# Regrouping the cross attention's averages: both halves in the even unit, context columns around them

### What does this kernel compute?

```python
def _L1_xattn_ref(x, latents, gamma_x, beta_x, gamma_l, beta_l, Wq, Wkv, Wo):
    xn = layer_norm(x, gamma_x, beta_x)
    ln = layer_norm(latents, gamma_l, beta_l)
    q = (ln @ Wq).reshape(b, m, h, d)
    kv_x = xn @ Wkv
    ...
    k_x = rope_rotate_k(k_x)
    ...
    k = jnp.concatenate([k_x, k_l], axis=2)
    v = jnp.concatenate([v_x, v_l], axis=2)
    sim = jnp.einsum('bhid,bhjd->bhij', q, k)
    attn = jax.nn.softmax(sim, axis=-1)
    out = jnp.einsum('bhij,bhjd->bhid', attn, v)
    out = jnp.transpose(out, (0, 2, 1, 3)).reshape(b, m, INNER)
    return out @ Wo
...
x = x + _L1_xattn_ref(ctx_1024, _layernorm(x, axis=-1), ...)
x = x + _L1_attn_ref(_layernorm(x, axis=-1), ...)
```

### What was edited?

Both halves of a pair's average now run in the even unit, and none in the odd one. In units n = 2 and n = 6 TensorE's order is: transposes of column half 0, all of average half 0, transposes of column half 1, all of average half 1. VectorE subtracts the first half of the columns ahead of the keys, and the second half between the two halves of the keys. ScalarE moves both halves of the average after its copy of the transposed weights, and starts on the first only when both are done.

```diff
     def rescaled(s, kk):
 
-        act.wait_ge(k.p4_A, 2 * s + kk + 1)
+        act.wait_ge(k.p4_A, 2 * s + 2)
...
-            if q >= 2:
-                rescaled(q // 2 - 1, n % 2)
             transposed4(q)
+            if q >= 2 and n % 2 == 0:
+                for kk in range(KD):
+                    rescaled(q // 2 - 1, kk)
...
             weights4(q)
+            if m_ == 2 and b + 1 < B:
+                context_columns(b + 1, 0)
             if q + 1 < 8 * T:
                 keys4(q + 1, 0)
+            if m_ == 2 and b + 1 < B:
+                context_columns(b + 1, 1)
+            if q + 1 < 8 * T:
                 keys4(q + 1, 1)
...
-            if m_ == 2 and b + 1 < B:
-                context_columns(b + 1, 0)
-                context_columns(b + 1, 1)
...
-    def average4(s, kk, chunks=range(KC + 1)):
+    def average4(s, kk):
         t, b = s // 4, s // 2
-        if kk == 0 and chunks[0] == 0:
+        if kk == 0:
...
-        if kk == 1:
-            pe.wait_ge(k.a4_u, 2 * s + 1)
-        for c in chunks:
+        for c in range(KC + 1):
...
-        if c == KC:
-            m.then_inc(k.p4_A, 1)
+        m.then_inc(k.p4_A, 1)
...
-            if more and q >= 2:
-                average4(q // 2 - 1, 0, range(0, KC // 2))
+            if q >= 2 and n % 2 == 0:
+                average4(q // 2 - 1, 0)
             if more:
                 pe.wait_ge(k.v4_cT, 4 * b + 6)
                 context_columns(b + 1, 1)
-            if more and q >= 2:
-                average4(q // 2 - 1, 0, range(KC // 2, KC + 1))
-            if not more and q >= 2:
-                average4(q // 2 - 1, n % 2)
+            if q >= 2 and n % 2 == 0:
+                average4(q // 2 - 1, 1)
```

### What did one profiled run look like?

How to read it: one execution, slowest core, us unless ns; L and a number is a source line. 1 busy time by engine, 2 the same in 40 slices (tenths; PEclk the granted TensorE clock), 3 DMA queues, 4 the chain that set the end, 5 groups by cost and what they waited for, 6 DMA issues and landing times.

```text
span 2472.7 us, 34526 instructions
## 1 busy us (share of the span) xinstructions
PE 2295.9 (93%) x13674; PEld 1946.9 (79%) x13674; DVE 1535.8 (62%) x3165; ACT 823.0 (33%) x1446; POOL 359.9 (15%) x312
## 2 busy tenths in 40 slices
PE   6999999999999999999798999999999999999679
PEld 5998989888888989888576777777767777777468
DVE  6877777676767667686566655655566555554242
ACT  2334343433434343443324233322323233222211
POOL 5333332222333223230000000000000000000000
PEclk8999999999999999999899999999999999999779
DMA  6111001011110100121110000000000000000224
GB/s 205 35 35 35 20 33 35 18 35 35 35 35 18 35 27 26 35 69 40 54 35 18 17 18 1 18 18 18 18 18 18 18 12 7 18 1 2 84 69 146
DMA packets 64416, 87.29 MB, mean 35 GB/s; under 512 B 5696, under 2 KB 55552, under 8 KB 64256
## 3 DMA queue, kind: packets, MB, share of 16 engines
q1 hardware_dynamic: 63680, 84.54, 10.5%
q10 hardware_dynamic: 576, 0.54, 0.1%
HBM read 84.02 MB, written 1.05 MB: 34 GB/s over the span
## 4 chain that ended last, share of the span: by engine, by line
PE 80%; DVE 14%; issue 3%; ACT 2%; ACTq 0%; DVEq 0%
PE bank L1658 13%; PE bank L1631 12%; PE bank L1939 9%; PE bank L1909 8%; PE bank L1894 5%; PE bank L1641 4%; PE bank L1966 2%; DVE kcs L1259 2%; PE bank L1920 2%; PE bank L1604 2%; PE bank L1668 1%; DVE mx L862 1%; PE bank L2007 1%; PE bank L1859 1%; PE bank L2014 1%
## 5 line engine op out<-in xcount | busy, mean ns | idle before, releaser
L1658 PE MATMUL bank<-probT_high,ctx_high 128*128 128x256 f32 x1024 | 296.1, 289 | 1.7 <-DVE probT_low L882 1.6
L493 ACT ACTIVATE probT_high<-bank 128x512 fp32r<-128x512 f32 x256 | 139.3, 596 | 460.2 <-PE bank L1641 460.2
L1658 PE MATMUL bank<-probT_high,ctx_low 128*128 128x256 f32 x1024 | 289.3, 283 | 0.0
L1658 PE MATMUL bank<-probT_low,ctx_high 128*128 128x256 f32 x1024 | 289.1, 282 | 0.0
L1939 PE MATMUL bank<-probT,ctx_buf 128*128 128x256 f32 x1024 | 255.1, 403 | 3.4 <-issue 2.9
L1909 PE MATMUL bank<-kcs,q_bd 128*128 128x512 f32 x512 | 234.5, 601 | 2.8 <-DVE kcs L1259 2.7
L1939 PEld LDWEIGHTS bank<-probT,ctx_buf 128*128 128x128 f32 x1024 | 203.3, 205 | 38.9 <-issue 6.4
L1631 PE MATMUL bank<-ctxT_high,qp_high 128*128 128x512 f32 x512 | 213.3, 417 | 5.2 <-DVE qp_low L828 5.2
L862 DVE TENSOR_REDUCE mx<-bank 128x1 f32<-128x1024 f32 x128 | 156.4, 1222 | 74.8 <-PE bank L1631 74.6
L1631 PE MATMUL bank<-ctxT_high,qp_low 128*128 128x512 f32 x512 | 202.5, 396 | 0.0
L1631 PE MATMUL bank<-ctxT_low,qp_high 128*128 128x512 f32 x512 | 200.9, 392 | 0.0
(11 more groups left out here) (316 smaller groups left out, 4423.9 us busy)
## 6 DMA issues: line engine op xcount, KB each, us to landing
ctxT_raw<-in_ctx_T SPq DMA_DIRECT2D x16, 1024.0 KB, 5.0
ctx_raw<-in_ctx SPq DMA_DIRECT2D x16, 1024.0 KB, 5.5
xn<-in_ctx SPq DMA_DIRECT2D x16, 1024.0 KB, 5.5
big<-in_L_ffn_W SPq DMA_DIRECT2D x8, 1024.0 KB, 8.1
ctx_buf<-in_L_ffn_W SPq DMA_DIRECT2D x4, 1024.0 KB, 8.3
rope<-in_L_ffn_W SPq DMA_DIRECT2D x2, 1024.0 KB, 5.1
kcs<-in_L_ffn_W SPq DMA_DIRECT2D x2, 1024.0 KB, 8.1
big<-in_L_xattn_Wq SPq DMA_DIRECT2D x1, 1024.0 KB, 5.1
```

What stands on the lines that cost most here:

```text
L493: act.activation(k.probT1[0][:, hf * 4:(hf + 1) * 4, pr * P:(pr + 1) * P], TP[hf].rearrange("p (c q) -> p c q", c=4), ACT.Copy).then_inc(k ...
L1658: m = pe.matmul(U[:, kk * 2 * P:(kk + 1) * 2 * P], k.ctx_hl[b][a][:, c, kk * P:(kk + 1) * P], k.probT1[p][:, c, :], start=c == 0 and a + p ...
```

### What were the times without the change?

| what | value |
|---|---|
| time, median of 3 (range) | 2471.98 us (2468.61 to 2473.4) |
| the profiled execution: time / span | 2474.06 us / 2472.7 us |
| TensorE matmul busy | 2295.9 us (93%) |
| VectorE busy | 1535.8 us (62%) |
| ScalarE busy | 823.0 us (33%) |
| mean granted TensorE clock | 0.964 |
| granted TensorE clock, 1550 to 1557 us | 1.00 |
| granted TensorE clock, 1561 to 1564 us | 0.50 |
| TensorE busy, 1500 to 1630 us | 121.22 of 130 us |

### What was expected?

The prediction took TensorE, nearly always busy in the cross attention, as the bound: 88 us gained, 85 given back, about 3 gained at the edges, net about 6 us faster, giving 2466 us, range 2448 to 2486.

### Did it help?

The edit hardly moved the run time (+0.36%).

The changed kernel takes 2480.52 us (median of 6 executions, 2478.56 to 2482.65) against 2471.64 us (6 executions, 2468.61 to 2473.9) for the kernel before: 1.0036 times as long, 95% interval 1.0023 to 1.0049. It is slower by 8.9 us. The profiled execution of the changed kernel took 2478.56 us, the fastest of its six, so the two spans (2472.7 and 2477.2 us) show only half of the difference.

A forecast was written before the change was run, and what follows sets the result against it.

The forecast's parts named there:

- the columns' wait and its half clock would go: Context columns' second half, even units: TensorE's wait and slow clock go, 15 units times 5.9, 88 us gained.
- the odd units would lose their cover: Odd units, once the average no longer covers TensorE's waits: 40 + 20 + 15 + 10, or 85 us given back.
- the clock would fall only in the eighth units: Eighth unit, before the transposes: 3.9 us idle, long enough for the clock to fall as well, 5.7 in all.
- the forecast gain of 6 us: Whole kernel: 88 us gained, 85 us given back, about 3 us of gain at the edges; net about 6 us faster.
- its strongest way to the other side: Second and sixth units: idles of 2 to 2.5 us also halve the clock, 1.8 us each over 15 units; 2490 us.
- Two terms of some 90 us: Cross attention: 88 us gained in the even units against 85 us given back in the odd units.

### Why was the prediction wrong?

**The main cause.** The change has two parts that work against each other. Moving VectorE's subtraction of the context columns ahead of the keys, alone, took the kernel from 2472.81 to 2420.9 us. Moving the second half of the average from the odd unit into the even one, alone, took it to 2521.75 us, because that average was what TensorE did in the odd unit while it waited for ScalarE and VectorE: with both parts, 75.6 us of waits stand there, and the granted clock falls 14 times behind them. Together they give 2480.52 us against 2471.64: the loss outweighs the gain by 8.9 us. ScalarE's new order came with the regrouping and was not run by itself, so that it adds nothing is not shown; but the lengths of the new waits follow without it from when the copies ended in the kernel before (3.9 us read there for `kl` in the eighth unit, 3.86 measured).

**That the columns' wait and its half clock would go: right.** The prediction took 88 us for 15 units, as 4.2 us of wait and 1.7 us of slow clock in each. In the trace the wait fell from 61.0 to 1.6 us, and the eight transposes behind it from 1.97 to 1.09 us. Behind the 15 waits TensorE had been busy for 62.5 us at a granted clock of 0.50; half of that, 31 us, is an estimate of what the half clock cost (the eight transposes took 1.97 us at 0.50), and with the 59.4 us of wait it makes about 91 us. It took both parts of the change: with either alone some 28 us of the wait stayed.

**That the odd units would lose their cover: right, and the waits were well sized.** Without the half clock, the prediction had 27 us of idle in the eighth units, 20 in the sixth, 15 in the second and 10 in the fourth, 72 us in all. The trace shows 27.4 us for `kl` in the eighth, 19.7 for the softmax and the keys in the sixth, 12.9 for `xT` in the second and 8.6 for the query copy in the fourth; another 7.0 us for the softmax and the keys stand in the first and the last tile, 75.6 us in all. Most of them could be read from the kernel before: the other engine's copy ended there at a time that did not depend on the average.

**That the clock would fall only in the eighth units: the step that failed.** The prediction let the clock fall behind the 3.9 us idles of the eighth units alone, seven times at 1.8 us, and put it at nothing in the second and sixth units. It fell 14 times: behind all seven of those idles (3.86 us or more), behind 3 of the 6 idles of 2.03 to 2.67 us in the second units, and in 4 of the 7 sixth units that have two idles of 0.99 to 1.00 and 1.40 us with 1.1 us of transposes between them (the first tile's, with 1.54 and 1.40 us, kept its clock). Scores that took 3.70 us behind such a pair of idles at full clock took 5.15 to 5.40 us in the four that fell.

In the 14 stretches at half clock TensorE was busy for 50.6 us; half of that, 25 us, is an estimate of what they cost, where the prediction had 13. Those 12 us turn the forecast gain of 6 us into a loss of about 6. The measured loss is 8.9 us between the medians and 4.5 us between the two profiled executions, so the sign and the size come out, and single microseconds do not. The prediction named this as its strongest way to the other side and priced it at 2490 us by letting the clock fall in all 15 of those units; it fell in 7.

With the idle odd units filled by matmuls that compute nothing useful, the granted clock stayed at 1.00 from 1212 to 2252 us and the kernel took 2461.64 us, 18.9 us less: the half clock behind the odd units' idles is worth about twice the whole difference measured. The added matmuls removed the falls of the eighth units as well, which the prediction had counted, and one new fall came in the last tile, so the 18.9 us are what 13 falls fewer gave: about 1.5 us a fall, somewhat below the 1.8 of the estimate.

**The error of method.** Two terms of some 90 us were subtracted to forecast 6. The kernel before held one idle of 1.82 us with the clock at 1.00 behind it and idles of 2.9 us and more with a fall; idles between them were taken to cost nothing, where the trace left it open. And the change was priced only as a whole; priced apart, its two parts have effects of -52 and +49 us, and these do not simply add, since both shorten the same wait for the columns.

### What carries over to other kernels?

Work that seems to be late on an in-order engine may be the cover for a wait in the place where it stands. Before moving it, read for each place it leaves what the next instruction waits for and when that is ready; that time minus the end of the work that stays is the idle that will open. When one change moves work on two engines, price and try the parts apart: here one part alone was worth 2%, and the other gave it all back.

### What did the runs show of the hardware that was not expected?

The same idles do not always cost the clock. In two tiles of the changed kernel the sixth unit has the same two idles to 0.01 us, and the scores behind them take 5.15 us in one and 3.70 in the other:

```profile
1545.17 5.15 PE L1912 MATMUL bank<-kcs,q_bd 128*128 128x512 f32 x8 [1.40 <-DVE kcs L1260]
...
1688.90 3.70 PE L1912 MATMUL bank<-kcs,q_bd 128*128 128x512 f32 x8 [1.40 <-DVE kcs L1260]
```

The granted clock was 0.59 from 1544 to 1548 us, and 1.00 from 1686 to 1692. So a pattern of idles this short has a chance of costing the clock, and not a fixed price. The other kernels show the same. With the averages regrouped but VectorE's order as before (2521.75 us), the sixth units have these idles to 0.03 us (but for the first tile, with 1.55 and 1.40) and none of the eight costs the clock, while the second units' idles of 2.04 to 2.06 us cost it in five of five; in the changed kernel idles of 2.03 to 2.06 us cost it in two of five. In the last tile an idle of 3.66 us left the clock at 1.00 in the changed kernel, and one of 3.65 us in that kernel was followed by 0.50. With VectorE's order alone (2420.9 us), seven idles of 2.38 to 2.41 us all cost it and six of 1.67 us did not. The length of one idle did not settle it.

The Trainium skill ("TensorE: Matmul & The Clock Gate", section "What's actually happening") says that the activity is watched in windows that run freely and are not reset when a kernel starts. That the same idles cost the clock in some tiles and not in others agrees with it, but no run here shifted them by a known time to test it.
